# First blocks' inverse deviation on ScalarE, a new order of the first products, and a last block in halves: a layernorm, attention and gate kernel

## The diff under test

1. The inverse deviation of blocks 0 to 3 is taken on ScalarE as exp(-0.5 ln(var + eps)), in two small activations per block; GpSimd makes only the offset from it. Block 0 is normalized on VectorE. A one-element Tanh after block 3 follows, where it stood at the start before.
2. The V weights are loaded second instead of third, block 5 before the K weights. The first V product stands ahead of block 1's transposes, the transposes of blocks 4 and 5 ahead of the stacked rows' transposes, and VectorE's and ScalarE's order follows. The high parts of the Q and K weights are rounded on GpSimd instead of ScalarE.
3. The two small products that spread the quantization scale go to a bank of PS instead of W[0]; VectorE takes the kernel's maximum ahead of K's low part, and the wait for the scale's inverse moves from the V projection to the first scores.
4. In the last block the A V of block 30 stands between the two halves of the gate's products, exponentials and roundings alternate by half, the last A V and the last two output products have banks of their own, GpSimd's output of block 29 waits for the last low part of A, and the final add is split: GpSimd takes columns 0 to 511 and VectorE 512 to 1023, each with a store of its own.

The diff (empty lines, semaphores and tile declarations left out):

```diff
+    LAST = 2 * NTB - 1
+    def h_bank(b):
+        return PS[:, 0:128] if b == LAST else W[3][:, 0:128]
+    def wo_bank(b, h):
+        return PS[:, (1 + h) * 512:(2 + h) * 512] if b == LAST else W[2 + h][:, :]
...
         x_load(0)
+        e.dma_start(va_st, va_hbm[:, :]).then_inc(ld_va, 16)
         x_load(1)
-        e.dma_start(va_st, va_hbm[:, :]).then_inc(ld_va, 16)
         x_load(2)
...
         x_load(4)
+        x_load(5)
         e.dma_start(G[1][:, :], wk_hbm[:, :]).then_inc(ld_wk, 16)
-        x_load(5)
         for b in range(6, NTB):
...
         for b in range(NTB, 2 * NTB):
-            if b >= NTB + 2:
+            if b >= NTB + 2 and b != LAST:
                 y_store(b - 2)
             a_transposes(b)
+            if b == LAST:
+                y_store(b - 2)
             res_load(b)
-        y_store(2 * NTB - 2)
-        y_store(2 * NTB - 1)
+        y_store(LAST - 1)
+        e.wait_ge(g_out, LAST + 1)
+        e.dma_start(y_hbm[LAST * 128:(LAST + 1) * 128, 0:512],
+                    xio[LAST % 2][:, 0:512]).then_inc(st_y[LAST % 2], 16)
         for i in range(2):
...
-            e.wait_ge(a_xn, b + 1)
+            if b == 0:
+                e.wait_ge(v_xn0, 1)
+            else:
+                e.wait_ge(a_xn, b)
             if b >= 2:
...
                 e.wait_ge(g_wql, 1)
-                e.wait_ge(a_wqh, 1)
             elif g < NG:
...
                         e.wait_ge(v_xt, g)
-                    if g == 3 and i == 0:
-                        e.wait_ge(v_is, 1)
             if g <= 1:
...
                         e.wait_ge(v_xl, NTB - 1 + j // 2)
+                        if j == 0:
+                            e.wait_ge(v_is, 1)
                 else:
...
-            if b > 0:
+            if b == LAST:
+                e.wait_ge(a_exp, 2 * b + 2)
+            elif b > 0:
                 e.wait_ge(v_w, 2 * b)
...
                 e.wait_ge(v_vl, (b // NTB + 1) * 8)
-            out = W[3][:, 0:128]
+            out = h_bank(b)
             for k in range(16):
...
                         e.wait_ge(g_wol, 1)
-                    if b % NTB > 0:
+                    if b % NTB > 0 and b != LAST:
                         e.wait_ge(v_w, 2 * (b - 1) + 1)
-                ps = W[2 + h][:, :]
+                ps = wo_bank(b, h)
                 e.matmul(ps, hTh[:, :], wo_h[:, hs], start=True, stop=False)
...
                 ffn(b, 0)
+                if b == LAST:
+                    av(b - 1)
                 ffn(b, 1)
-                if b > b0:
+                if b > b0 and b != LAST:
                     av(b - 1)
...
         x_transposes(0)
+        v_and_xa(0, 0, 0)
         x_transposes(1)
-        v_and_xa(0, 0, 0)
         x_transposes(2)
...
         q_proj(0)
-        xa_transposes(0)
         x_transposes(4)
         x_transposes(5)
+        xa_transposes(0)
         k_proj(0)
...
         e.wait_ge(v_kmax, 1)
-        e.wait_ge(v_xal, 5)
-        e.matmul(W[0][0:1, 0:128], kmaxc[:, :], identf[:, :], start=True, stop=True,
+        e.wait_ge(v_xl, 15)
+        e.matmul(PS[0:1, 0:128], kmaxc[:, :], identf[:, :], start=True, stop=True,
                  is_transpose=True).then_inc(p_kt, 1)
...
         e.wait_ge(v_ones, 1)
-        e.matmul(W[0][:, 0:3], onesr[0:1, :], ksc[0:1, 0:3], start=True,
+        e.matmul(PS[:, 0:3], onesr[0:1, :], ksc[0:1, 0:3], start=True,
                  stop=True).then_inc(p_kb, 1)
...
                                 Alu.mult).then_inc(v_rs, 1)
+                if b == LAST:
+                    h_low(b - 1)
                 gate(b, 1)
-                if b > b0:
+                if b > b0 and b != LAST:
                     h_low(b - 1)
...
         stats(0)
+        e.wait_ge(a_rstd, 1)
+        e.tensor_scalar(x_row(0)[:, :], x_row(0)[:, :], mv[:, 0:1], rstd[:, 0:1], Alu.subtract,
+                        Alu.mult).then_inc(v_xn0, 1)
         stats(1)
+        x_low(0)
         stats(2)
         stats(3)
-        x_low(0)
+        stats(4)
         x_low(1)
-        stats(4)
+        stats(5)
         x_low(2)
-        stats(5)
         x_low(3)
         va_low(0, 0)
+        va_low(0, 1)
         stats(6)
-        va_low(0, 1)
         stats(7)
         q_low(0)
-        xa_copy(0)
         x_low(4)
         x_low(5)
+        xa_copy(0)
         stats(8)
...
         kernel_max(3)
-        k_low(2)
         e.wait_ge(v_amax, 4)
         e.tensor_reduce(kmaxc[:, :], km[:, :], AX.X, Alu.max).then_inc(v_kmax, 1)
+        k_low(2)
         xa_copy(2)
         e.wait_ge(p_kt, 1)
-        e.tensor_copy(krow[:, :], W[0][0:1, 0:128]).then_inc(v_krow, 1)
+        e.tensor_copy(krow[:, :], PS[0:1, 0:128]).then_inc(v_krow, 1)
         e.wait_ge(v_krow, 1)
...
         e.wait_ge(p_kb, 1)
-        e.tensor_copy(invsc[:, :], W[0][:, 0:3]).then_inc(v_is, 1)
+        e.tensor_copy(invsc[:, :], PS[:, 0:3]).then_inc(v_is, 1)
         q_low(3)
...
         h_low(2 * NTB - 1)
-        w_half(2 * NTB - 1, 0)
-        w_half(2 * NTB - 1, 1)
+        w_half(LAST, 0)
+        w_half(LAST, 1)
+        e.wait_ge(v_w, 2 * LAST + 2)
+        e.wait_ge(ld_res[LAST % 2], 16 * NTB)
+        e.tensor_tensor(xio[LAST % 2][:, 512:1024], G[LAST % 2][:, 512:1024],
+                        xio[LAST % 2][:, 512:1024], Alu.add).then_inc(v_out, 1)
...
-            e.wait_ge(g_inv, inverse_of(b) + 1)
+            if b < 4:
+                e.wait_ge(a_rstd, b + 1)
+                e.wait_ge(g_nmr, b)
+            else:
+                e.wait_ge(g_inv, inverse_of(b) + 1)
             e.activation(x_row(b)[:, :], x_row(b)[:, :], Act.Identity, bias=nmr[:, b:b + 1],
...
+        def inverse(b):
+            e.wait_ge(v_mv, b + 1)
+            if b == 0:
+                e.wait_ge(g_half, 2)
+            e.activation(lnv[:, b:b + 1], mv[:, 2 * b + 1:2 * b + 2], Act.Ln, bias=epsb[:, 0:1],
+                         scale=1.0).then_inc(a_ln, 1)
+            e.wait_ge(a_ln, b + 1)
+            e.activation(rstd[:, b:b + 1], lnv[:, b:b + 1], Act.Exp, bias=0.0,
+                         scale=-0.5).then_inc(a_rstd, 1)
...
             normalize(b)
-            e.wait_ge(a_xn, b + 1)
+            e.wait_ge(a_xn, b)
             if b >= NTB + 2:
...
                                  accum_out=asum2[:, 2 * i + h:2 * i + h + 1]).then_inc(a_exp, 1)
-                for h in range(2):
-                    hs = slice(h * 1024, (h + 1) * 1024)
-                    e.wait_ge(a_exp, 2 * b + h + 1)
-                    if b >= 1:
-                        e.wait_ge(t_a[h], 32 * b)
-                    e.copy(Ah[:, hs], A_sb[:, hs]).then_inc(a_ah, 1)
+                    if b == LAST:
+                        a_high(b, h)
+                if b != LAST:
+                    a_high(b, 0)
+                    a_high(b, 1)
                 gate_tanh(b, 0)
...
                     x_high(NORM[b])
+                if b == LAST:
+                    h_high(b - 1)
                 gate_tanh(b, 1)
-                if b > b0:
+                if b > b0 and b != LAST:
                     h_high(b - 1)
...
         e.wait_ge(v_ones, 1)
-        e.activation(warm[0:1, :], onesr[0:1, 0:1], Act.Tanh, bias=0.0, scale=1.0)
-        normalize(0)
+        e.activation(warm[0:1, :], onesr[0:1, 0:1], Act.Ln, bias=0.0, scale=1.0)
+        inverse(0)
         e.wait_ge(ld_va, 16)
         e.copy(va_h[:, :], va_st).then_inc(a_vah, 1)
+        xT_high(0)
+        inverse(1)
         normalize(1)
-        xT_high(0)
+        inverse(2)
+        normalize(2)
+        inverse(3)
         xT_high(1)
-        normalize(2)
-        e.wait_ge(ld_wq, 16)
-        e.copy(wq_h[:, :], G[0][:, :]).then_inc(a_wqh, 1)
         normalize(3)
...
         xT_high(3)
-        e.wait_ge(ld_wk, 16)
-        e.copy(wk_h[:, :], G[1][:, :]).then_inc(a_wkh, 1)
+        va_high(0, 0)
+        e.activation(warm[0:1, :], onesr[0:1, 0:1], Act.Tanh, bias=0.0, scale=1.0)
         normalize(4)
+        va_high(0, 1)
         normalize(5)
-        va_high(0, 0)
-        va_high(0, 1)
         e.wait_ge(g_wql, 1)
...
         attention(NTB)
-        h_high(2 * NTB - 1)
+        h_high(LAST)
+        e.wait_ge(v_out, 1)
+        e.dma_start(y_hbm[LAST * 128:(LAST + 1) * 128, 512:1024],
+                    xio[LAST % 2][:, 512:1024]).then_inc(st_last, 16)
+        e.wait_ge(st_last, 16)
     def gpsimd_program(e):
+        def offset(b):
+            e.wait_ge(a_rstd, b + 1)
+            e.tensor_scalar(nmr[:, b:b + 1], mv[:, 2 * b:2 * b + 1], rstd[:, b:b + 1], -1.0,
+                            Alu.mult, Alu.mult).then_inc(g_nmr, 1)
...
         def output(b):
+            if b == LAST - 2:
+                e.wait_ge(v_al, 2 * LAST + 2)
             e.wait_ge(v_w, 2 * b + 2)
...
             e.memset(tv[:, :, 96:97], 1.0).then_inc(g_set, 1)
+        e.memset(epsb[:, :], LN_EPS).then_inc(g_half, 1)
         e.memset(mhalf[:, :], -0.5).then_inc(g_half, 1)
-        e.wait_ge(g_half, 1)
-        inverse(0)
-        inverse(1)
         e.wait_ge(a_vah, 1)
```

(43 more changed lines are left out.)

## The program it belongs to

```python
xn = (x - mean(x)) / sqrt(var(x) + 1e-5)            # x: 16 x 2048 x 1024, fp32
q, k, v = xn @ w_q, xn @ w_k, xn @ w_v              # one head of 128
A = softmax(q @ k.T / sqrt(128))
s = ((A @ v) * head_dim_mask) @ w_o                 # back to 1024
scale = max(abs(kernel)) / 7
w = clip(round(kernel / scale), -8, 7) * scale      # 1024 x 1024, simulated int4
g = silu(xn @ w + bias + (xn @ a) @ b)              # a: 1024 x 16, b: 16 x 1024
out = x + s * g
```

## Where the time went without the edit

| what | value |
|---|---|
| time, median of 3 runs | 631.31 us (630.45 to 631.43) |
| the profiled execution's own time | 632.83 us |
| its span on the slowest core | 631.2 us (cores 626.4 to 631.2) |
| PE busy | 599.0 us, 95% |
| DVE busy | 380.8 us, 60% |
| ACT busy | 281.4 us, 45% |
| POOL busy | 177.3 us, 28% |
| granted TensorE clock, by core | 0.994 to 0.998 |

### Profiler output for the unedited kernel

How to read it: one execution, slowest core, us unless ns; L and a number is a source line. 1 busy time by engine, 2 the same in 40 slices (tenths; PEclk the granted TensorE clock), 3 DMA queues, 4 the chain that set the end, 5 groups by cost and what they waited for, 6 DMA issues and landing times.

```text
span 631.2 us, 12835 instructions; the slowest of 8 cores (626.4 to 631.2 us)
## 1 busy us (share of the span) xinstructions
PE 599.0 (95%) x4515; PEld 353.1 (56%) x4515; DVE 380.8 (60%) x604; ACT 281.4 (45%) x429; POOL 177.3 (28%) x218
## 2 busy tenths in 40 slices
PE   0799989999999999999999999999999999999993
PEld 0658656455655555565557666455556555555552
DVE  3568954767667767676754411465666566656652
ACT  2557516556354466453444521344434333444430
POOL 3533307033422333334244820002211111121112
PEclk9999989999999999999999999999999999999998
DMA  7974320568989999999898740196766778556875
GB/s 236 322 246 134 101 68 1 72 154 189 226 191 195 220 193 206 202 190 220 184 201 203 161 75 1 23 167 146 135 171 157 152 144 164 150 134 163 148 165 127
DMA packets 184286, 99.99 MB, mean 158 GB/s; under 512 B 170784, under 2 KB 170784, under 8 KB 183712
## 3 DMA queue, kind: packets, MB, share of 16 engines
q1 hardware_dynamic: 182064, 91.84, 66.0%
q10 hardware_dynamic: 2160, 7.34, 4.2%
HBM read 40.44 MB, written 16.78 MB: 91 GB/s over the span
## 4 chain that ended last, share of the span: by engine, by line
PE 92%; issue 2%; POOL 1%; DMA 1%; DVE 1%; ACT 1%; POOLq 0%; DVEq 0%; ACTq 0%
PE W L438 18%; PE W L437 18%; PE W L458 5%; PE W L460 5%; PE W L459 5%; PE PS L419 4%; PE PS L418 4%; PE PS L417 4%; PE W L387 2%; PE W L388 2%; PE W L389 2%; PE PS L333 2%; PE PS L331 2%; PE W L443 2%; PE PS L335 2%
## 5 line engine op out<-in xcount | busy, mean ns | idle before, releaser
L437 PE MATMUL W<-q_sb,xTh 128*128 128x512 bf16 x512 | 194.0, 379 | 0.0
L438 PE MATMUL W<-q_sb,xTl 128*128 128x512 bf16 x512 | 194.0, 379 | 0.0
L1034 POOL TENSOR_TENSOR xio<-G,xio 128x1024 f32<-128x1024 f32 x32 | 75.4, 2357 | 310.2 <-DVE G L633 310.2
L875 ACT ACTIVATE A_sb<-PS,nmax 128x1024 f32<-128x1024 f32 x64 | 70.7, 1110 | 126.4 <-DVE nmax L660 126.4
L672 DVE TENSOR_TENSOR Al<-A_sb,Ah 128x1024 bf16<-128x1024 f32 x64 | 84.4, 1358 | 54.9 <-ACT Ah L884 54.9
L657 DVE TENSOR_REDUCE nm<-PS 128x1 f32<-128x1024 f32 x64 | 78.1, 1224 | 18.7 <-PE PS L419 16.7
L458 PE MATMUL W<-ATh,Vh 128*128 128x128 bf16 x512 | 87.4, 219 | 1.4 <-DVE G L633 1.4
L459 PE MATMUL W<-ATh,Vl 128*128 128x128 bf16 x512 | 87.4, 219 | 0.0
L460 PE MATMUL W<-ATl,Vh 128*128 128x128 bf16 x512 | 87.4, 219 | 0.0
L438 PEld LDWEIGHTS W<-q_sb,xTl 128*128 128x128 bf16 x512 | 50.1, 98 | 60.4
L437 PEld LDWEIGHTS W<-q_sb,xTh 128*128 128x128 bf16 x512 | 50.1, 98 | 60.4
(11 more groups left out here) (123 smaller groups left out, 928.7 us busy)
## 6 DMA issues: line engine op xcount, KB each, us to landing
xio<-x SPq DMA_DIRECT2D x32, 512.0 KB, 4.3
y<-xio SPq DMA_DIRECT2D x32, 512.0 KB, 3.0
xin<-x SPq DMA_DIRECT2D x20, 512.0 KB, 5.2
xin<-x ACTq DMA_DIRECT2D x12, 512.0 KB, 4.6
arena<-kern SPq DMA_DIRECT2D x4, 1024.0 KB, 10.1
ATh<-Ah SPq DMA_TRANSPOSE x64, 3.3
ATl<-Al SPq DMA_TRANSPOSE x64, 3.4
xio<-va SPq DMA_DIRECT2D x1, 576.0 KB, 9.9
```

Of the source, the lines that this page charges most:

```text
L437: e.matmul(ps, xT_chunk(xTh, c, b), mv_, start=c == 0, stop=False)
L438: e.matmul(ps, xT_chunk(xTl, c, b), mv_, start=False, stop=False)
L875: e.activation(A_sb[:, h * 1024:(h + 1) * 1024], PS[:, h * 1024:(h + 1) * 1024], Act.Exp, bias=nmax[:, i:i + 1], scale=1.0, accum_out=asum ...
L1034: e.tensor_tensor(xio[b % 2], G[b % 2][:, :], xio[b % 2], Alu.add).then_inc(g_out, 1)
```

## Expected

The prediction took TensorE to bound the kernel, busy for 599.0 of 631.2 us. Its terms, 3.5 + 2 + 4.3 = 9.8 us, less some overlap or loss, gave about 9.3 us, hence 622.0 us, between 619.0 and 626.0.

## On the chip

Run time went down by 1.4%.

The changed kernel takes 622.22 us (median of 4 runs, 621.43 to 623.06); the kernel before, timed beside it, 631.01 us. The ratio is 0.9861, 95% interval 0.9844 to 0.9879: 8.8 us faster.

The account below looks back on a forecast made before the run.

Parts of the forecast that it names:

- The first forecast term: Head, up to the Q projection: about 3.5 us less and no more.
- The chain in front: Head, before the first transposes: two ScalarE operations and one VectorE pass, about 2 us, replace eight GpSimd operations and a ScalarE pass.
- the transposes of blocks 1 and 2 no longer hide behind block 0's eviction: Head: block 1's and 2's transposes no longer hide behind evictions, one reason for no more than 3.5 us there.
- The rounding of the Q weights on GpSimd: Head: this rounding, now on GpSimd, comes next and limits the gain there to about 3.5 us.
- The second, "about 2 us": Before attention: the wait for the stacked rows (1.2) and most of the kernel's maximum's (1.6) go, together about 2 us.
- The third, 4.3 us at the end: Tail: about 2.3 us less up to the end of the last A V, and about 2 us less from the final add.
- the wait of 1.13 for the low half of h goes: Tail: TensorE's 1.13 us wait for the low half of h disappears, part of about 2.3 us less.
- The A V's wait for the output products' evictions: Tail: the last A V no longer waits for these evictions but then for its transposes, part of about 2.3 us less.
- the forecast 2: Tail: the final add of 2.34 on GpSimd becomes two parallel halves, half the store behind each, about 2 us less.
- The rival: ScalarE, head: Ln and Exp reload tables twice per block, some 10 us, time about 635; slower was given 0.03.

## Looking back

### Why the prediction was right, and where its terms were not

**The time was right:** 622.0 us were predicted, between 619 and 626, and 622.22 were measured. The main cause of the measured 8.8 us is that three stretches in which TensorE stood idle became shorter, and that nothing between them takes the time back. On a core that no late load disturbs, the stretch up to the first K product lost 2.9 us, the one from there to the first scores 2.2, and the one behind them 3.2, together 8.3 of the 620.6 us that the core took from its first statistics. Each alone in the kernel before shortened it: the head 631.38 to 626.32 us, the scale's products to 627.86, the last block to 628.34.

**The first forecast term, 3.5 us up to the Q projection, was too large: 1.3 us on that core.** The chain in front was sized rightly: the two ScalarE operations and the VectorE pass are done 1.8 us after mean and variance, and the first V product came 3.3 us earlier. But the transposes of blocks 1 and 2 no longer hide behind block 0's eviction, as the prediction feared: they now stand between the first and second V products and take 3.0 us there, where block 2's alone took 1.1; that is the largest piece of the 2.0 us given back. Another is pace, which the prediction had not priced: the matmuls of the first V product start 0.12 us apart to the last, where before those at its end were 0.06 apart, and the product takes 2.8 us instead of 2.0. The rounding of the Q weights on GpSimd, named as the next limit, never held TensorE.

**The second, "about 2 us" for the waits for the stacked rows and the kernel's maximum, was too small.** The stretch from the Q to the K projection, where the first stood (1.3), lost 1.5 us. The second, with the wait for the scale's inverse (0.4) and a gap of 0.2, gave 2.2; the prediction had left those two out and taken only a part of the 1.6. The same wait had a price that the list of waits doesn't show: on three of eight cores the granted clock fell to its lower level after it, 1.7 us more, and with the scale's part changed alone that was gone on all eight.

**The third, 4.3 us at the end, was 3.2.** The step that failed is "the wait of 1.13 for the low half of h goes": it is still 1.14. The change also holds GpSimd's output of block 29 until A's last low part; the first gate of the last block needs that output's buffer and starts 2.7 us late, and the low half of h stands behind it on VectorE. Removing the hold removed this wait, yet the kernel took 622.91 us, the same: the first low part of A then took 2.38 us instead of 1.23, the last A V waited 1.03 us for A's transposes and the final add 0.97 us for the residual's load. From the first scores to the end every core took 0.8 to 1.5 us longer, so the hold saved more than its wait cost. The A V's wait for the output products' evictions (1.38) did go, and from block 31's output products to the end the kernel gained 1.65 us of the forecast 2: the two halves of the final add, forecast as parallel, took 1.8 us together where the whole had taken 2.34, and half the store landed 0.5 us sooner.

**The rival, that Ln and Exp reload ScalarE's tables for each block, did not happen.** The trace has two table loads in the whole kernel, one before the first Ln and one before the Tanh behind the first V eviction:

```profile
L955 ACT ACT_TABLE_LOAD x1 | 1.3, 1283 | 2.3 <-DVE onesr L716 2.3
...
L971 ACT ACT_TABLE_LOAD x1 | 1.3, 1283 | 0.0
```

The Trainium skill, page "ScalarE: Activation LUTs", section "Table sets: the hidden batching unit", states that one set holds both Exp and Ln, so that the pair costs one load; the trace agrees, with no load between the eight activations.

**That the terms' errors cancelled was luck.** Too much was forecast for the head (2.2 us) and the end (1.1), too little for the waits between (1.7). The 0.5 us that are left of the 8.8 were not traced to one cause; they concern which core is the slowest: three cores lost a low clock, while two of eight in the changed kernel wait 1.5 and 2.6 us longer for block 0's low part than the others, behind a late load of block 1. Moving that low part ahead did not help: block 1's normalization then came later on every core, TensorE worked at half its pace until about 27 us on six of eight, and the kernel took 623.78 us.

### What to carry to other kernels

Price a head or a tail stage by stage on the same core, from a mark that both traces have; the slowest core of each trace can be another one, with another accident. Before counting a wait as removed, follow what its releaser waits for in the new order: here a hold on GpSimd delayed a VectorE gate, and that the low half of h. And find what would end last without it, since the transposes and a load stood right behind.

### What the runs showed of the hardware

- A wait of 1.57 us of TensorE, among products that had kept it busy, was followed on three of eight cores by a stretch at 1.2 GHz (products 0.43 us apart instead of 0.21), and on the others by none; in two more traces with this wait, one core of eight had it. Where the wait was gone, no core had it in that stretch. With block 0's low part moved ahead, waits of up to 1.29 us in the head were followed by the same on two of eight cores (granted clock 0.53 from 20.00 to 27.25 us).
- The granted clock does not show every slow stretch. Near the start it reads 1.00 while the matmuls of the first V product begin 0.12 us apart, as they do on the two cores where it reads 0.53; later they begin 0.06 us apart.
- The landing of the first of several loads depended on what was issued behind it. With the V weights second, block 0's statistics started by 7.2 us on all 32 cores of four traces; with block 1 second, at 7.5 us or later on 11 of 32 cores of four traces. How the transfers share the engines to do this was not shown.
- Of two overlapping adds of 128x512 fp32 on VectorE and GpSimd, the one begun second is held up: VectorE's, begun 0.63 us after GpSimd's 1.27, took 1.18 us and ended 0.54 us after it; begun first, without the hold, it took 0.69, and GpSimd's took 1.77 and ended 1.12 us after it. VectorE's first low part of A took 2.38 us beside GpSimd's output of block 29 and 1.23 without. The Trainium skill, "GPSIMD Engine Reference", section "Specifications", says that the two engines share their SBUF interfaces and contend where a VectorE instruction has two SBUF inputs; these numbers agree.
- Half the store saved little: 256 KB took 2.1 to 2.4 us to land at the end of the changed kernel on its eight cores, beside 2.6 to 2.8 us for the last 512 KB of the kernel before.
